# Decoder layer on 8 cores: fewer filling products, the root inside the exp, and a shorter cross softmax

### What is the reference?

```python
# x (4, 256, 128), ctx (4, 1601, 64), all f32
def attn(x):                       # 8 heads of 16, causal
    q, k, v = split(x @ w_qkv)
    s = q @ k.T / 4 + head_scale * (q[:3] . dir) * (k[:3] . dir)
    return softmax(mask(s)) @ v @ w_out
def xattn(x, ctx):                 # one head of 128, 1601 keys
    q, k, v = x @ Wq + bq, ctx @ Wk + bk, ctx @ Wv + bv
    return softmax(q @ k.T) @ v
def ffn(x):                        # 8 experts, best 2 by sigmoid gate, one shared
    w = top2_shares(sigmoid(x @ gate_w + bias))
    combined = sum_e w[e] * 0.1 * (gelu(x @ up_w[e] + up_b[e]) @ down_w[e] + down_b[e])
    shared = 0.1 * (gelu(x @ sw_up + sb_up) @ sw_down + sb_down)
    out = shared + combined
    return out / (max|out| + 1e-6)
x = x + attn(layernorm(x)); x = x + xattn(layernorm(x), ctx); x = x + ffn(layernorm(x))
```

### Which lines change?

- 26 products of zeros at the start instead of 48, none among the turns.
- The own tokens' mean and variance go to the end before the other tokens' begin; their roots are taken right after v is cleared, and x0 (the centred tokens) is made on GpSimd.
- Cross attention: the query is multiplied with the standard deviation instead of the root, with the bias row added in the same instruction (qx), and the root is the scale of the exp. The bias products on the scores are gone; the maxima are plain maxima of the raw scores, brought into scale by small steps. The late keys have one maximum and one exp (577 columns that lie side by side across two banks).
- The products of Wv and bv are made during self attention. The early and late sums are kept apart to the end, each scaled by its own row (crdenT), and go through Wv as two accumulating products. The sum of a run stands ahead of later turns.
- Two experts (UNSCALED = 2) work on unscaled tokens, and their results are scaled afterwards.
- The sums of self attention go over four heads with four row groups, and x1 comes before its turned form.

```diff
+EARLY = 1024
 STEPS = [((0, 256, 0, 0), (256, 512, 0, 1)),
-         ((512, 768, 256, 2), (768, 1024, 256, 3)),
-         ((1024, 1408, 512, 4), (1408, NK, 512, 5))]
+         ((512, 768, 256, 2), (768, EARLY, 256, 3)),
+         ((EARLY, 1313, 512, 4), (1313, NK, 512, 5))]
 HALF = [[(lo, hi) for lo, hi, _, _ in parts] for parts in zip(*STEPS)]
...
-FILL_LOAD = 48
-FILL_TURNS = 4
+FILL_LOAD = 26
+UNSCALED = 2
...
+        early_bank, late_bank = bank(1)[:, 0:P], bank(3)[:, 0:P]
+        late_width = STEPS[2][0][1] - STEPS[2][0][0]
+        late_scores = odd[:, BANK - late_width:BANK - late_width + NK - EARLY]
...
             g.memset(v[:], 0.0).then_inc(v_cleared, 1)
             pool.wait_ge(v_cleared, 1)
+            rstd_of(0)
+            rstd_of(1)
+            g.tensor_scalar(x0[:, 1:V], xf("x_own"), mean_var[:, 0, 0:1], None, ALU.subtract)
+            g.tensor_copy(x0[:, 0:1], mean_var[:, 0, 0:1]).then_inc(x0_ready, 1)
...
-            rstd_of(0)
-            rstd_of(1)
+            pool.wait_ge(var_ready, 3)
+            g.tensor_tensor(sd[:], var_eps[:, 2:3], halves[:, 1:2], ALU.pow).then_inc(sd_ready, 1)
             rstd_of(2)
             pool.wait_ge(rstd_ready, 3)
             pool.wait_ge(raw_ready, 1)
-            g.tensor_scalar(minus_bk[:], qx_raw[:, P:P + 1], rstd[:, 2:3], w2n[:, P + 2:P + 3],
+            g.tensor_scalar(q_bk[:], qx_raw[:, P:P + 1], rstd[:, 2:3], w2[:, P + 2:P + 3],
                             ALU.mult, ALU.add).then_inc(bk_ready, 1)
...
-            mm(bank(7)[:, 0:C], xnT[:, 0:P], qf("wv"), start=True, stop=True)
             pe.wait_ge(other_ready, 1)
             mm(bank(5)[:, 0:P], wkg[:], xnT[:, P:T], start=True, stop=True).then_inc(k_filled, 1)
+            mm(bank(7)[:, 0:C], xnT[:, 0:P], qf("wv"), start=True, stop=True)
             mm(bank(7)[:, C:2 * C], xnT[:, P:T], qf("wv"), start=True, stop=True).then_inc(v_filled, 1)
...
+            mm(wv_bank, cf("wvT2"), centre[:], start=True, stop=True)
...
-            fill(FILL_TURNS, 4)
-            turn_head(5)
-            sum_heads((0, 1), 0)
-            turn_head(6)
+            mm(bv_bank, cf("bv"), centre[:], start=True, stop=True).then_inc(wv_filled, 1)
             pe.wait_ge(x0_ready, 1)
             mm(x1cT_bank, x0[:, 1:V], ident[:], start=True, stop=False)
+            turn_head(5)
+            turn_head(6)
             pe.wait_ge(probsT_ready[0], 1)
             turn_head(7)
-            sum_heads((2, 3), 1)
+            pe.wait_ge(probsT_ready[1], 1)
+            sum_heads(range(GROUPS))
             pe.wait_ge(rden_ready, 1)
             tr(rden_bank, rden_wide[:], ident[:]).then_inc(rden_turned, 1)
-            sum_heads((6,), 3)
-            sum_heads((4, 5), 2)
-            sum_heads((7,), 4).then_inc(sum_filled, 1)
+            for n in range(2, 5):
+                pe.wait_ge(probsT_ready[n], 1)
+            sum_heads(range(GROUPS, H)).then_inc(sum_filled, 1)
             mm(x1_bank, ident[:], x0[:], start=True, stop=False)
 
             pe.wait_ge(wout_ready, 1)
             pe.wait_ge(oT_ready, 1)
+            mm(x1_bank, oT[:], wout[:], start=False, stop=True).then_inc(x1_filled, 1)
             mm(x1cT_bank, wout[:, 1:V], oT[:], start=False, stop=True).then_inc(x1cT_filled, 1)
-            mm(x1_bank, oT[:], wout[:], start=False, stop=True).then_inc(x1_filled, 1)
-            def step(s, query, first, signal=None):
+            pe.wait_ge(w2_ready, 1)
+            pe.wait_ge(x1cT_ready, 1)
+            mm(raw_bank[:, 0:P], w2[:, 0:P], x1cT[:], start=True, stop=True)
+            mm(raw_bank[:, P:P + 1], x1cT[:], w2[:, P:P + 1], start=True, stop=True).then_inc(qx_filled, 1)
+            pe.wait_ge(raw_ready, 1)
+            pe.wait_ge(sd_ready, 1)
+            tr(sd_bank, sd[:].to_broadcast([P, P]), ident[:]).then_inc(sd_turned, 1)
+            def step(s):
                 for half, (lo, hi, at, b) in enumerate(STEPS[s]):
                     rows = slice(half * KD, (half + 1) * KD)
-                    last = mm(bank(b)[:, 0:hi - lo], query[rows], cT[rows, at:at + hi - lo],
-                              start=first, stop=not first)
-                if signal is not None:
-                    last.then_inc(signal, 1)
+                    to = BANK - (hi - lo) if half == 0 else 0
+                    last = mm(bank(b)[:, to:to + hi - lo], qx[rows], cT[rows, at:at + hi - lo],
+                              start=True, stop=True)
+                last.then_inc(cscore_filled, 1)
 
             pe.wait_ge(cT_loaded, 16)
-            pe.wait_ge(w2_ready, 1)
-            minus_bq = w2n[:, P + 1:P + 2].to_broadcast([P, P])
-            step(0, minus_bq, True)
-            pe.wait_ge(x1cT_ready, 1)
-            mm(raw_bank[:, 0:P], w2n[:, 0:P], x1cT[:], start=True, stop=True)
-            mm(raw_bank[:, P:P + 1], x1cT[:], w2n[:, P:P + 1], start=True, stop=True).then_inc(qx_filled, 1)
-            step(1, minus_bq, True)
-            step(2, minus_bq, True)
-            pe.wait_ge(raw_ready, 1)
-            pe.wait_ge(rstd_ready, 3)
-            tr(rstd_bank, rstd[:, 2:3].to_broadcast([P, P]), ident[:]).then_inc(rstd_turned, 1)
             pe.wait_ge(qx_ready, 1)
-            for s in range(len(STEPS)):
-                step(s, qx, False, cscore_filled)
-            mm(wv_bank, cf("wvT2"), centre[:], start=True, stop=True)
-            mm(bv_bank, cf("bv"), centre[:], start=True, stop=True).then_inc(wv_filled, 1)
+            step(0)
+            step(1)
+            pe.wait_ge(wv_ready, 1)
+            step(2)
+            pe.wait_ge(ones_ready, 1)
+            mm(x2cT_bank, ident[:], x1cT[:], start=True, stop=False)
+            mm(x2cT_bank, bv[:, 1:V], ones[:], start=False, stop=False)
+            mm(x1_bank, ones[:], bv[:], start=False, stop=False, skip_group_check=True)
...
+            def values(n, last):
+                pe.wait_ge(mixed_ready, n + 1)
+                mm(x2cT_bank, wv2[:, 1:V], mixed[:, n, :], start=False, stop=last).then_inc(x2cT_filled, 1)
+            def values_x2(n, last):
+                mm(x1_bank, mixed[:, n, :], wv2[:], start=False, stop=last, skip_group_check=True
+                   ).then_inc(x2_filled, 1)
             pe.wait_ge(crows_loaded, 16)
             pe.wait_ge(cprobs_ready, 1)
             turn_run(0)
             pe.wait_ge(cprobs_ready, 2)
             turn_run(1)
-            pe.wait_ge(wv_ready, 1)
-            pe.wait_ge(rescale_ready, 1)
-            tr(rescale_bank, rescale[:].to_broadcast([P, P]), ident[:]).then_inc(rescale_turned, 1)
+            sum_run(0, early_bank, (0, 1), ())
             pe.wait_ge(cprobs_ready, 3)
             turn_run(2)
-            sum_run(0, early_bank, (0, 1), ())
-            pe.wait_ge(cprobs_ready, 4)
+            sum_run(1, early_bank, (), (6, 7)).then_inc(mixed_filled, 1)
             turn_run(3)
-            sum_run(1, early_bank, (), (6, 7)).then_inc(early_filled, 1)
-            mm(x2cT_bank, ident[:], x1cT[:], start=True, stop=False)
-            pe.wait_ge(ones_ready, 1)
-            mm(x2cT_bank, bv[:, 1:V], ones[:], start=False, stop=False)
-            mm(x1_bank, ones[:], bv[:], start=False, stop=False, skip_group_check=True)
-            pe.wait_ge(rescaleT_ready, 1)
             pe.wait_ge(crden_ready, 1)
-            tr(crden_bank, crden[:].to_broadcast([P, P]), ident[:]).then_inc(crden_turned, 1)
-            pe.wait_ge(early_scaled, 1)
-            mm(mixed_bank, ident[:], early[:], start=True, stop=False)
-            sum_run(2, mixed_bank, (), ())
-            sum_run(3, mixed_bank, (), (KT - 2, KT - 1)).then_inc(mixed_filled, 1)
-            pe.wait_ge(mixed_ready, 1)
-            mm(x2cT_bank, wv2[:, 1:V], mixed[:], start=False, stop=True).then_inc(x2cT_filled, 1)
-            mm(x1_bank, mixed[:], wv2[:], start=False, stop=True, skip_group_check=True).then_inc(x2_filled, 1)
+            for n in range(2):
+                last = tr(crden_bank[:, n * P:(n + 1) * P], crden[:, n:n + 1].to_broadcast([P, P]), ident[:])
+            last.then_inc(crden_turned, 1)
+            sum_run(2, late_bank, (8, 9), ())
+            sum_run(3, late_bank, (), (KT - 2, KT - 1)).then_inc(mixed_filled, 1)
+            values(0, False)
+            values(1, True)
+            values_x2(0, False)
+            values_x2(1, True)
...
-                              x3T[:] if e else x3cT[:], start=True, stop=True)
-                    if e + i == 0:
-                        pe.wait_ge(rstd_ready, 4)
-                        tr(rstd3_bank, rstd[:, 3:4].to_broadcast([P, P]), ident[:]
-                           ).then_inc(rstd_turned, 1)
...
-            up(0)
+            for e in range(UNSCALED):
+                up(e)
+            pe.wait_ge(rstd_ready, 4)
+            tr(rstd3_bank, rstd[:, 3:4].to_broadcast([P, P]), ident[:]).then_inc(rstd_turned, 1)
             pe.wait_ge(ffn_loaded, 16)
             pe.wait_ge(x3T_ready, 1)
             mm(gate_bank, x3T[:], ff("gate_w"), start=True, stop=True).then_inc(gate_filled, 1)
```

(219 more changed lines are left out.)

### What did one profiled run look like?

How to read it: one execution, slowest core, us unless ns; L and a number is a source line. 1 busy time by engine, 2 the same in 40 slices (tenths; PEclk the granted TensorE clock), 3 DMA queues, 4 the chain that set the end, 5 groups by cost and what they waited for, 6 DMA issues and landing times.

```text
span 52.8 us, 1081 instructions; the slowest of 8 cores (51.5 to 52.8 us)
## 1 busy us (share of the span) xinstructions
PE 45.1 (85%) x390; PEld 37.7 (71%) x390; DVE 25.4 (48%) x87; ACT 24.9 (47%) x87; POOL 7.2 (14%) x25
## 2 busy tenths in 40 slices
PE   2999968999999897990999965999999999999600
PEld 2999957559776681821667842999999999999500
DVE  1036424599563202399693022482898554236440
ACT  0740035399914220009953482259978556854000
POOL 4877200000000041000000004056000000000000
PEclk9999999999999999999999999999999999999999
DMA  0487999998999999987300000000000000000001
GB/s 0 138 152 188 233 293 292 333 326 298 345 317 366 345 354 335 302 252 231 129 12 6 0 0 0 0 0 6 0 0 0 0 0 12 0 0 0 0 0 50
DMA packets 1733, 7.01 MB, mean 133 GB/s; under 512 B 320, under 2 KB 832, under 8 KB 1344
## 3 DMA queue, kind: packets, MB, share of 16 engines
q1 hardware_dynamic: 1440, 6.55, 40.5%
q10 hardware_dynamic: 288, 0.40, 2.7%
HBM read 6.88 MB, written 0.07 MB: 132 GB/s over the span
## 4 chain that ended last, share of the span: by engine, by line
PE 83%; DVE 4%; ACT 4%; issue 2%; POOL 1%; DVEq 0%
PE odd L520 15%; PE even L505 15%; PE odd L321 10%; PE even L426 5%; PE even L453 4%; PE odd L461 4%; PE even L372 4%; PE odd L384 3%; PE odd L426 2%; PE even L354 1%; ACT cprobs L593 1%; PE odd L354 1%; PE even L327 1%; POOL rstd L272 1%; PE odd L327 1%
## 5 line engine op out<-in xcount | busy, mean ns | idle before, releaser
L636 ACT ACTIVATE hid<-even,ffn_in 128x128 f32<-128x128 f32 x32 | 8.9, 374 | 3.1 <-PE even L505 3.1
L520 PE MATMUL odd<-expert_in,hid 128*128 128x128 f32 x72 | 9.2, 275 | 0.0
L520 PEld LDWEIGHTS odd<-expert_in,hid 128*128 128x128 f32 x72 | 8.6, 192 | 0.0
L505 PE MATMUL even<-x3T,expert_in 128*128 128x128 f32 x64 | 8.4, 277 | 0.0
L505 PEld LDWEIGHTS even<-x3T,expert_in 128*128 128x128 f32 x64 | 7.7, 192 | 0.0
L321 PE MATMUL odd<-zeros 128*128 128x128 bf16 x52 | 5.7, 307 | 1.0 <-DVE zeros L650 1.0
L321 PEld LDWEIGHTS odd<-zeros 128*128 128x128 bf16 x52 | 5.3, 145 | 1.0 <-DVE zeros L650 1.0
L272 POOL TENSOR_TENSOR rstd<-var_eps,minus_half 128x1 f32<-128x1 f32 x4 | 2.2, 554 | 25.2 <-ACT squares L550 25.1
L807 DVE SCALAR_TENSOR_TENSOR acc<-odd,mix,acc 128x128 f32<-128x128 f32 x8 | 2.8, 351 | 4.2 <-PE odd L520 4.1
L453 PE MATMUL even<-ident,cprobs 128*128 128x128 f32 (+1 forms) x13 | 2.2, 287 | 1.3 <-ACT cprobs L593 1.3
L453 PEld LDWEIGHTS even<-ident,cprobs 128*128 128x128 f32 (+1 forms) x13 | 1.3, 144 | 2.1 <-issue 1.7
(11 more groups left out here) (190 smaller groups left out, 75.0 us busy)
## 6 DMA issues: line engine op xcount, KB each, us to landing
expert_in<-expert_w SPq DMA_DIRECT2D x3, 1536.0 KB, 16.5
down_b_in<-down_b SPq DMA_DIRECT2D x1, 576.0 KB, 21.6
cT<-ctxT SPq DMA_DIRECT2D x1, 448.0 KB, 6.7
crows<-ctx_rows SPq DMA_DIRECT2D x1, 416.0 KB, 8.1
cross_in<-cross_pack ACTq DMA_DIRECT2D x1, 257.5 KB, 6.1
key_in<-key_pack ACTq DMA_DIRECT2D x1, 129.0 KB, 2.9
qv_in<-qv_pack SPq DMA_DIRECT2D x1, 129.0 KB, 5.7
x_in<-x_pack SPq DMA_DIRECT2D x1, 128.0 KB, 2.7
```

The costliest lines, as they stand in the source:

```text
L505: last = mm(up_bank[e % 4][:, i * P:(i + 1) * P], up_in(e, i), x3T[:] if e else x3cT[:], start=True, stop=True)
L520: last = mm(b, hid[:, e % 4, i, :], down_in(e, i), start=(i == 0), stop=(e < E and i == IT - 1))
L636: a.activation(hid[:, e % 4, i, :], up_bank[e % 4][:, i * P:(i + 1) * P] if e else pre[:, i, :], ACT.Gelu, bias=ff("up_b")[:, e * IT + i:e ...
```

### What were the times without the change?

| | before |
|---|---|
| device time, median of 3 runs | 54.78 us |
| profiled execution: device time / span of its slowest core | 54.65 us / 52.8 us |
| spans of the 8 cores | 51.5 to 52.8 us |
| TensorE products busy | 45.1 us, 85% of the span, 390 |
| VectorE / ScalarE / GpSimd busy | 25.4 / 24.9 / 7.2 us |
| chain of waits, share of TensorE | 83% |
| granted TensorE clock, mean | 1.000 (0.995 on one core) |

### What was predicted before the run?

TensorE was taken to bound the kernel almost throughout, with 83% of the chain of waits. Savings of 1.0 + 0.4 + 1.0 + 1.5 = 3.9 us, with 0.2 kept back for new waits, gave 51.1 us, between 50.2 and 52.6.

### Did it help?

The edit cost 3.5% of the run time.

The changed kernel took 56.59 us (median of 4 runs, 56.09 to 56.83) against 54.78 us before (54.57 to 54.81): a ratio of 1.035 (95% interval 1.031 to 1.040), slower by 1.8 us where 51.1 us was forecast. In the experiments, ratios leave out runs in which one die stood apart or that lay over 1.5% above the fastest of the same kernel; where too few runs were left, only the median of all is given.

What follows compares the result with a forecast made beforehand.

Steps and rivals of the forecast that it cites:

- Opening: Start to first self-attention scores: 26 zero products end near 3.8 us, scores move from 9.34 to about 8.3, saving 1.0 us.
- The clock as the strongest other side: First 4 us of expert products at the lower clock take 4 us more, time about 55.1 us; slower 0.04.
- Self attention, 0.4 us: Four zero products go, two for Wv and bv come, the 32 sums over four row groups shrink: about 0.4 us.
- Up to the cross query, 1.0 us: From oT: bias products leave TensorE, final query near 2.85 us after oT instead of 3.9 us, saving 1.0 us.
- Cross softmax, 1.8 us, less 0.3 at the experts' start: Fewer exp, rescale and bias steps bring squares forward 1.8 us; feed-forward start gives 0.3 back: 1.5 us.
- 2.9 was forecast for this part: Scores to last instruction: terms of 0.4 (self attention), 1.0 (up to cross scores) and 1.5 us (cross softmax, feed-forward start).

### Why was the prediction wrong?

**The main cause.** TensorE ran at half rate for several microseconds, for want of filler. The changed kernel took 56.59 us; with 48 zeros instead of 26 at its start it took 54.02, with 33 zeros in the waits of cross attention 55.11, with both 52.88 us, and the kernel before took 54.68 to 54.83. So the opening cost 2.57 us, cross attention 1.48, both 3.71 (less than their sum, as the slowest core need not be the same), and they turned a saving of 1.8 us (ratio 0.964) into a loss of 1.8 us. The other reading, that the change's new waits and small steps cost the time, falls: by it, 55 added products should have cost time. Of the 5.5 us between the forecast 51.1 and the measured 56.59 us, the half rate is 3.7 us; the other 1.8 us are savings that were sized too large or, in the opening, cannot be had while 48 zeros stand in front.

**Opening: with 26 zeros instead of 48 they end near 3.8 us, and the scores come 1.0 us earlier.** The failed step. The end was right (3.9 us), but the zeros were counted as time only, and they are also what brings TensorE to full rate and keeps it busy until the projections. Each takes 0.110 us at the start, and in the kernel before the same product took 0.055 us later on, beside a recorded clock of 1.00 both times. The kernel before with nothing changed but 26 zeros took 56.62 us against 54.83, its first scores on a slow core 626 to 791 ns a product against 374 to 478. On the changed kernel's slowest core the rate had risen by 4.2 us (masks in 0.60 us), fell while TensorE waited 1.5 us for the query pack, and stayed at half until about 14 us; self attention reached oT at 19.31 us, against 16.91 before. On another core it had not risen when the scores came.

A late query pack by itself does not explain this. It landed at 7.86 us there, against 6.85 us on the slowest core before; with the 1.35 us that core 0 took from the first projection to the scores at full rate, the scores would have begun at about 9.3 us (an estimate), level with 9.34 before. They began at 10.41 us, and from there to oT went 8.90 us against 7.49 on core 0: 2.6 us of half rate in all. The forecast gain did exist on core 0 (scores at 7.55 us), where the rate had risen in time, but the slowest core sets the time.

**The clock as the strongest other side.** The prediction named it, priced it at 4 us for the first expert products and gave slower 4%. The mechanism was right and its place wrong: the expert products stayed at 0.89 us a group; half rate came in the opening and from the making of the cross query on, on core 0 from about 18.5 to 21.6 us (cross scores 2.09 us instead of 1.14), on the slowest core at 28 to 31 us (first sums 1.12 us instead of 0.59 to 0.66), on three others for more than 6 us. The chance was far too small, because the removed bias products and zeros were counted as pure savings, while they were also all that kept TensorE busy in those waits.

**Self attention, 0.4 us.** Too large. Scores to oT took 7.49 us on core 0, at full rate, against 7.57: the sums did shrink, but a copy of probsT (0.42 us), the reciprocal and rden_wide on VectorE now stand in the chain.

**Up to the cross query, 1.0 us.** Right: oT to qx took 2.98 instead of 3.93 us, so the bias products had been in the way.

**Cross softmax, 1.8 us, less 0.3 at the experts' start.** Mis-sized. With the rate held (core 0, 48 zeros at the start and 33 in the waits), qx to the first expert product and the squares beside it took 10.08 us against 11.05 from qx to the squares before: 0.97 us. The added zeros hold at most some 0.15 us of the rest (from qx to the first sums 5.69 us, against 5.54 us without them on a core that was at full rate there). The exp with the root as a scale from SBUF took 773 ns against 662 for the same 512 columns; the Trainium skill, page "ScalarE: Activation LUTs", section "What ACT_TABLE_LOAD costs", says that each scale or bias operand given as a column of one value per partition adds about 93 ns, and by that page the 111 ns here are near. The two also read their columns from differently laid banks, and no run separates this. Beside it, two copies of 0.7 us now follow each other on VectorE. From there to the first down product 4.12 us against 4.17, and that group took 1.37 us instead of 0.89, since it waits for gelu: 0.4 given back, near the 0.3 forecast. So 0.5 us came of the 1.5 forecast.

Measured from the scores to the last instruction with the rate held: 48.11 - 8.59 = 39.52 us against 50.44 - 9.34 = 41.10. That is 1.6 us, where 2.9 was forecast for this part, and it is most of the 1.8 us by which this kernel beat the kernel before.

### What carries over to other kernels?

A product that computes nothing may still be what the rest runs on: before taking filler or cheap work from TensorE's queue, look at what it does in the stretch after, and put products of zeros where it only waits. Judge the rate by the duration of like products (374 or 629 ns here), on every core, and not by the recorded clock alone. The rate rose and fell on each core at its own moment, and the slowest core sets the time: core 0 gained (a span of 50.1 us against 52.8 before), while the slowest took 55.0 us.

### What was not expected of the hardware?

- TensorE began at half rate on all cores while the record said 1.00: 0.110 us for a product of zeros that later took 0.055 us. The moment of the rise differed by core: 48 zeros took 4.15 to 5.30 us. Once risen the rate was not safe: on the changed kernel's slowest core it was lost within 4 us, over a wait of 1.5 us.
- In cross attention the fall was recorded, as 0.50, and followed a stretch with TensorE about half busy (core 0, from about 18.5 us). On core 4 of the same run a like stretch (busy for 0.52, 0.63 and 0.40 us from 20 to 23 us) left it at 1.00, and it fell only after the next one (0.46 and 0.58 us from 25 to 27 us), at 27.8 us.
- The query pack, 129 KB, landed 3.6 to 6.7 us after its issue on the cores of one run; a late one lengthens the idle stretch in which the rate is lost, but core 5 was slow (first scores 710 ns) with its pack landed after 3.8 us.
